# A two-layer graph network step on one core: the first norm moved to the transposed layout, with means spread through DRAM

**Trace summary.** How to read it: one execution, slowest core, us unless ns; L and a number is a source line. 1 busy time by engine, 2 the same in 40 slices (tenths; PEclk the granted TensorE clock), 3 DMA queues, 4 the chain that set the end, 5 groups by cost and what they waited for, 6 DMA issues and landing times.

```text
span 630.4 us, 21351 instructions
## 1 busy us (share of the span) xinstructions
PE 605.4 (96%) x5554; PEld 563.7 (89%) x5554; DVE 536.5 (85%) x2149; ACT 534.0 (85%) x1606; POOL 457.6 (73%) x1000
## 2 busy tenths in 40 slices
PE   7688999999999999999999999999999999999986
PEld 6587899999999999999999999999999999998764
DVE  4778899898998888899888899998889899897762
ACT  3237999888989898898989888998988898988994
POOL 3336887877777787777778777777787877776672
PEclk8989999999999999999999999999999999999989
DMA  5146566666665565666555665655566665544550
GB/s 200 68 98 179 143 175 154 174 153 154 177 155 148 152 167 150 166 167 157 151 150 158 157 175 150 165 150 151 152 169 161 152 166 155 152 120 124 135 118 35
DMA packets 50997, 94.30 MB, mean 150 GB/s; under 512 B 9233, under 2 KB 9234, under 8 KB 50962
## 3 DMA queue, kind: packets, MB, share of 16 engines
q1 hardware_dynamic: 50962, 93.89, 57.2%
HBM read 26.74 MB, written 8.39 MB: 56 GB/s over the span
## 4 chain that ended last, share of the span: by engine, by line
PE 87%; DVE 4%; ACT 4%; issue 2%; SPq 1%; DMA 1%; POOL 1%; POOLq 0%; DVEq 0%; ACTq 0%
PE ps_front L304 48%; PE ps_t L313 17%; PE ps_s L331 9%; PE ps_ctx L353 9%; PE ps_front L313 4%; ACT probs L491 2%; SPq L238 1%; DVE y L611 1%; DVE stats L595 0%; DMA adjq_sb<-adjq 0%; POOL probs L804 0%; DMA mask<-adjq_sb 0%; DVE ctxt_lo L743 0%; DVE masked L624 0%; DVE nbr_in_lo L717 0%
## 5 line engine op out<-in xcount | busy, mean ns | idle before, releaser
L804 POOL TENSOR_SCALAR probs<-probs,inv_sum 128x256 f32<-128x256 f32 x512 | 243.3, 488 | 34.6 <-DVE inv_sum L634 34.3
L491 ACT ACTIVATE probs<-masked,neg_max 128x256 f32<-128x256 f32 x512 | 258.1, 516 | 4.6 <-POOL neg_max L795 4.2
L624 DVE CUSTOM_DVE_ANT_0 masked<-ps_s,mask 128x256 f32<-128x256 f32 x512 | 194.5, 418 | 34.9 <-PE ps_s L331 31.2
L313 PE MATMUL ps_t<-ident,probs 128*128 128x128 f32 x1024 | 134.9, 274 | 1.9 <-ACT attn_t_last L506 1.0
L313 PEld LDWEIGHTS ps_t<-ident,probs 128*128 128x128 f32 x1024 | 116.3, 141 | 3.3 <-POOL probs L804 2.4
L331 PE MATMUL ps_s<-kq_stack 96*128 96x256 f32 x512 | 114.8, 306 | 2.6 <-DMA kq_stack<-kq 1.9
L795 POOL TENSOR_SCALAR neg_max<-row_max 128x2 f32<-128x2 f32 x256 | 56.1, 223 | 74.5 <-DVE row_max L624 42.1
L491 ACT ACTIVATION_READ_ACCUMULATOR probs<-masked,neg_max 128x1 f32 x512 | 105.6, 206 | 0.0
L506 ACT ACTIVATE attn_t_first<-ps_t 128x512 f32<-128x512 f32 x128 | 75.8, 592 | 33.6 <-PE ps_t L313 33.6
L331 PEld LDWEIGHTS ps_s<-kq_stack 96*128 96x128 f32 x512 | 78.4, 191 | 4.6 <-DVE row_max L624 3.3
L506 ACT ACTIVATE attn_t_last<-ps_t 128x512 f32<-128x512 f32 x128 | 78.3, 613 | 0.5 <-PE ps_t L313 0.5
(11 more groups left out here) (78 smaller groups left out, 1564.1 us busy)
## 6 DMA issues: line engine op xcount, KB each, us to landing
kq_stack<-kq SPq DMA_DIRECT2D x384, 128.0 KB, 2.4
x_sb<-x SPq DMA_DIRECT2D x32, 256.0 KB, 2.7
adjt_sb<-adjt SPq DMA_DIRECT2D x32, 256.0 KB, 2.8
adjq_sb<-adjq SPq DMA_DIRECT2D x32, 256.0 KB, 2.7
mask<-adjq_sb SPq DMA_DIRECT2D x32, 256.0 KB, 2.3
out<-out_sb SPq DMA_DIRECT2D x32, 256.0 KB, 2.7
w_raw<-w SPq DMA_DIRECT2D x2, 256.0 KB, 3.5
w_raw<-wq SPq DMA_DIRECT2D x1, 256.0 KB, 4.8
```

The source lines that it names most:

```text
L313: last = nc.tensor.transpose(dst[:, f, t * P:t * P + P], src[:, t, f * P:f * P + P], ident[:, :])
L491: last = nc.scalar.activation(probs[p][:, t, :], masked[p][:, t, :], ACT.Exp, bias=neg_max[:, p, t:t + 1], scale=SCALE2, accum_out=row_sum ...
L624: last = v.tensor_tensor_reduce(out=masked[p][:, t, :], in0=ps_s[g % 2][:, t, :], in1=mask[m][:, t, :], scale=1.0, scalar=LOWEST, op0=ALU. ...
L804: last = gp.tensor_scalar(probs[p][:, t, :], probs[p][:, t, :], inv_sum[:, p, t:t + 1], 0.0, ALU.mult, ALU.add)
```

**Old kernel.**

| | before |
|---|---|
| time, three runs | 633.24 us median (630.3 to 634.48) |
| profiled execution | 632.49 us, its span 630.4 us |
| TensorE (PE) busy | 605.4 us (96%) |
| VectorE (DVE) busy | 536.5 us (85%) |
| ScalarE (ACT) busy | 534.0 us (85%) |
| GpSimd (POOL) busy | 457.6 us (73%) |
| chain that ended last | PE 87%, DVE 4%, ACT 4%, issue 2% |
| DMA | 94.30 MB, mean 150 GB/s, queue 1 at 57.2% of 16 engines |

**Task.**

```python
# x, adj: (32, 256, 256) fp32; 8 heads of 32; adj has a diagonal and about 1% other entries, all >= 0
def _layernorm(x, axis=-1, eps=1e-05):
    m = jnp.mean(x, axis=axis, keepdims=True)
    v = jnp.var(x, axis=axis, keepdims=True)
    return (x - m) / jnp.sqrt(v + eps)

h = jnp.maximum(_layernorm(x), 0.0)                       # norm 1
agg = einsum('bij,bjf->bif', adj, h) / maximum(sum(adj, -1), 1e-6)
x = x + relu(concat([h, agg], 2) @ W.T)                   # layer 0

h = jnp.maximum(_layernorm(x), 0.0)                       # norm 2
q, k, v = h @ Wq.T + bq, h @ Wk.T + bk, h @ Wv.T + bv     # split in 8 heads
scores = q @ k.T * 32**-0.5 * (adj + adj)
x = x + (softmax(scores) @ v) @ Wo.T + bo                 # layer 1
```

**Change tried.** The host also lays out x transposed (`xt`: features on partitions, nodes along the row), and the kernel loads it for each batch. The means of a batch's nodes, one for each partition in `mv1`, are written to a small DRAM buffer and read back spread over all partitions; VectorE subtracts them from `xt_sb` in place, and the relu parts are taken from there. The scale 1/sqrt(var) is left out of h, as it is positive: it is multiplied into the rows of the transposed adjacency (GpSimd, two more 128x256 operations) and into `self_part` (ScalarE, two 128x256 activations in place of one 128x512). `y1`, its two scaling operations on VectorE and its four transposes on TensorE go. `xt_sb`, `mean_wide` and `mean_dram` are single buffers, and the two transfers of the means, with the waits on them, sit in the sync engine's queue between the stack transfers of heads 0, 1 and 2. The order in which the first iterations do their work is otherwise the same.

```diff
--- before.py
+++ after.py
@@ -81,7 +81,7 @@
     return dram[i[0] * 2 + i[1]]
 
 
-def build(nc, x, adjq, adjt, w0, wq, wk, wv, wo, bq, bk, bv, bo, out):
+def build(nc, x, xt, adjq, adjt, w0, wq, wk, wv, wo, bq, bk, bv, bo, out):
     B = x.shape[0]
     assert B % 2 == 0 and B >= 16 and N == 2 * P and F == 2 * P
 
@@ -119,7 +119,9 @@
         mv1, mv2 = sb("mv1", [P, T, 2]), sb("mv2", [P, T, 2])
         var1, var2 = sb("var1", [P, T]), sb("var2", [P, T])
         rstd1, rstd2 = sb("rstd1", [P, T]), sb("rstd2", [P, T])
-        y1, y2 = sb("y1", [P, T, F]), sb("y2", [P, T, F])
+        y2 = sb("y2", [P, T, F])
+        xt_sb, mean_wide = sb("xt_sb", [P, T, N]), sb("mean_wide", [P, N])
+        mean_dram = nc.dram_tensor("mean_dram", (T, P), F32, kind="Internal").ap()
         at = (sb("at_hi", [P, T, N], F32R), sb("at_lo", [P, T, N], F32R))
         h1t = (sb("h1t_hi", [P, T, N], F32R), sb("h1t_lo", [P, T, N], F32R))
         nbr_in = (sb("nbr_in_hi", [P, T, F], F32R), sb("nbr_in_lo", [P, T, F], F32R))
@@ -173,9 +175,11 @@
         s_ctx_hi, s_ctx_lo = sem("s_ctx_hi"), sem("s_ctx_lo")
         s_out, s_added = sem("s_out"), sem("s_added")
         s_stats1, s_mv1, s_var1 = sem("s_stats1"), sem("s_mv1"), sem("s_var1")
-        s_rstd1, s_y1 = sem("s_rstd1"), sem("s_y1")
+        s_rstd1, s_centred = sem("s_rstd1"), sem("s_centred")
+        s_xt, s_mean_out, s_mean_wide = sems("s_xt"), sems("s_mean_out"), sems("s_mean_wide")
+        s_at_scaled = sem("s_at_scaled")
         s_at_hi, s_at_lo = sem("s_at_hi"), sem("s_at_lo")
-        s_y1t, s_h1t_hi, s_h1t_lo = sem("s_y1t"), sem("s_h1t_hi"), sem("s_h1t_lo")
+        s_h1t_hi, s_h1t_lo = sem("s_h1t_hi"), sem("s_h1t_lo")
         s_nbr_in, s_nbr_in_hi, s_nbr_in_lo = sem("s_nbr_in"), sem("s_nbr_in_hi"), sem("s_nbr_in_lo")
         s_self, s_self_copied = sem("s_self"), sem("s_self_copied")
         s_nbr = sem("s_nbr")
@@ -260,6 +264,9 @@
                     wait_count(sp, s_x1, m, 1, -1)
                     pass_waits(sp, s_passed)
                     sp.dma_start(x_sb[m[1] % 2][:, :, :], batch_of(x, m)).then_inc(s_x[m[1] % 2], 16)
+                    wait_count(sp, s_h1t_lo, m, 1, 0)
+                    pass_waits(sp, s_passed)
+                    sp.dma_start(xt_sb[:, :, :], batch_of(xt, m)).then_inc(s_xt[m[1] % 2], 16)
                     if at_start(m, 0):
                         load_first_layer()
                     wait_count(sp, s_at_lo, m, 1, -1)
@@ -277,8 +284,31 @@
                     for s_part in (s_q_hi, s_q_lo, s_k_hi, s_k_lo):
                         wait_count(sp, s_part, m, 1, 1)
                         pass_waits(sp, s_passed)
-                    for j in range(G):
-                        stack(m, j)
+                    stack(m, 0)
+                if there(i, 4):
+                    m = shifted(i, 4)
+
+                    wait_count(sp, s_mv1, m, 1, 1)
+                    pass_waits(sp, s_passed)
+                    if there(m, -1):
+                        wait_dma(sp, s_mean_wide, shifted(m, -1))
+                        pass_waits(sp, s_passed)
+                    sp.dma_start(mean_dram.rearrange("t q -> q t"), mv1[:, :, 0],
+                                 allow_slow_non_contiguous=True).then_inc(s_mean_out[m[1] % 2], 16)
+                if there(i, 1):
+                    stack(shifted(i, 1), 1)
+                if there(i, 4):
+                    m = shifted(i, 4)
+
+                    wait_dma(sp, s_mean_out, m)
+                    pass_waits(sp, s_passed)
+                    wait_count(sp, s_centred, m, 1, 0)
+                    pass_waits(sp, s_passed)
+                    sp.dma_start(mean_wide[:, :], mean_dram.rearrange("t q -> (t q)").unsqueeze(0).to_broadcast([P, N]))\
+                      .then_inc(s_mean_wide[m[1] % 2], 16)
+                if there(i, 1):
+                    for j in (2, 3):
+                        stack(shifted(i, 1), j)
                 if there(i, 2):
                     m = shifted(i, 2)
 
@@ -378,28 +408,18 @@
                         m = shifted(i, 2)
 
                         wait_count(pe, s_y2, m, 1, 1)
-                        bank_read(pe, (s_k_lo, shifted(m, -1)),
-                                      (s_h1t_lo, shifted(m, 1)),
-                                      (s_h2t_lo, shifted(m, -1)))
+                        bank_read(pe, (s_k_lo, shifted(m, -1)))
                         transposed(ps_front[2], y2).then_inc(s_y2t, 1)
-                    if g == 6 and there(i, 4):
-                        m = shifted(i, 4)
-
-                        wait_count(pe, s_y1, m, 1, 1)
-                        bank_read(pe, (s_h2t_lo, shifted(m, -2)),
-                                      (s_h1t_lo, shifted(m, -1)))
-                        transposed(ps_front[2], y1).then_inc(s_y1t, 1)
-                        if at_start(m, 0):
-                            warm(WARM_PRODUCT)
-                        if at_start(m, 1):
-                            warm(WARM_SECOND)
+                    if g == 6 and at_start(i, -4):
+                        warm(WARM_PRODUCT)
+                    if g == 6 and at_start(i, -3):
+                        warm(WARM_SECOND)
                     if head_there(i, g + 2):
                         scores(i, g + 2)
                     if g == 0 and there(i, 1):
                         m = shifted(i, 1)
 
                         wait_count(pe, s_h2t_lo, m, 1, 1)
-                        bank_read(pe, (s_h1t_lo, shifted(m, 2)), (s_h2t_lo, m))
                         product(ps_front[2], W, h2t, first_s=WK).then_inc(s_k, 1)
                     if g == 0 and there(i, 3):
                         m = shifted(i, 3)
@@ -536,8 +556,11 @@
 
                         wait_count(act, s_self, m, 1, 1)
                         wait_count(act, s_l0_sum, m, 1, 0)
-                        nc.scalar.activation(self_part[:, :, :], ps_front[0][:, :, :], copy)\
-                          .then_inc(s_self_copied, 1)
+                        wait_count(act, s_rstd1, m, 1, 1)
+                        for t in range(T):
+                            last = nc.scalar.activation(self_part[:, t, :], ps_front[0][:, t, :], ACT.Identity,
+                                                        scale=rstd1[:, t:t + 1])
+                        last.then_inc(s_self_copied, 1)
                         if at_start(m, 0):
                             act.wait_ge(s_w_qk, 16 * 4)
                             rounded_weights(WQ, WV)
@@ -576,9 +599,9 @@
                     if g == 7 and there(i, 4):
                         m = shifted(i, 4)
 
-                        wait_count(act, s_y1t, m, 1, 1)
+                        wait_count(act, s_centred, m, 1, 1)
                         wait_count(act, s_nbr_in, m, 1, 0)
-                        nc.scalar.activation(h1t[0][:, :, :], ps_front[2][:, :, :], ACT.Relu)\
+                        nc.scalar.activation(h1t[0][:, :, :], xt_sb[:, :, :], ACT.Relu)\
                           .then_inc(s_h1t_hi, 1)
                     if head_there(i, g):
                         exponentials(i, g)
@@ -636,7 +659,7 @@
             def h1t_remainder(m):
 
                 wait_count(dve, s_h1t_hi, m, 1, 1)
-                v.scalar_tensor_tensor(h1t[1][:, :, :], ps_front[2][:, :, :], 0.0, f32(h1t[0][:, :, :]),
+                v.scalar_tensor_tensor(h1t[1][:, :, :], xt_sb[:, :, :], 0.0, f32(h1t[0][:, :, :]),
                                        ALU.max, ALU.subtract).then_inc(s_h1t_lo, 1)
 
             def iteration(i):
@@ -708,9 +731,14 @@
 
                         wait_dma(dve, s_x, m)
                         wait_count(dve, s_rstd1, m, 1, 0)
-                        wait_count(dve, s_y1, m, 1, 0)
+                        if there(m, -1):
+                            wait_dma(dve, s_mean_out, shifted(m, -1))
                         statistics(m, x_sb[m[1] % 2], stats1, mv1, s_stats1, s_mv1)
-                    if g == 3 and there(i, 3):
+                    if g in (4, 5) and head_there(i, g - 1):
+                        inverse_sums(i, g - 1)
+                    if g == 5 and at_start(i, -4):
+                        weight_remainders(W0 + T, WQ, 1)
+                    if g == 4 and there(i, 3):
                         m = shifted(i, 3)
 
                         wait_count(dve, s_nbr_in_hi, m, 1, 1)
@@ -718,16 +746,6 @@
                          .then_inc(s_nbr_in_lo, 1)
                         if at_start(m, 1):
                             weight_remainders(WV, WO + T, 4)
-                    if g in (4, 5) and head_there(i, g - 1):
-                        inverse_sums(i, g - 1)
-                    if g == 5 and at_start(i, -4):
-                        weight_remainders(W0 + T, WQ, 1)
-                    if g == 5 and there(i, 4):
-                        m = shifted(i, 4)
-
-                        wait_count(dve, s_rstd1, m, 1, 1)
-                        wait_count(dve, s_y1t, m, 1, 0)
```

(24 more changed lines are left out.)

**Outcome.** Change in run time: +45.0%.

| | before | after |
|---|---|---|
| time | 633.62 us median (630.3 to 634.48) | 917.87 us median (915.44 to 919.7) |
| ratio | | 1.450 (95% interval 1.443 to 1.456) |
| span of the profiled execution | 630.4 us | 917.9 us |
| PE busy | 605.4 us (96%) | 685.0 us (75%) |
| median landing of the stack transfers | 2.4 us | 4.3 us |

The page of the changed kernel: busy tenths and the granted clock of TensorE (PEclk, in tenths of 2.4 GHz) in 40 slices, then the chain that ended last, then the DMA issues (count, KB each, median us to landing).

A forecast was written before the change was run, and what follows sets the result against it. The prediction took TensorE to bound the steady part: 633.2 us less 10 for the steady iterations plus 6 for the fill gave 629 us, 8 times in 10 between 619 and 643.

The forecast's parts named there:

- the price of the round trip: Steady iteration, sync queue: two transfers of the means at 2.3 to 2.4 us each, with issues about 5.5 us.
- a slot of 5.9 us: Steady iteration: time from means ready (312.31) to VectorE's subtraction ahead of the masked scores (318.2); the transfers barely fit.
- The way to end slower: Sync queue waits for means every iteration; subtraction and stacks 1 us too late: about 655 us; chance of slower 0.22.
- The 10 us of the steady part: 28 steady iterations: four transposes gone, 0.43 us each iteration, 12 us in all; 80 to 100% counted, likeliest 10 us.
- The fill, for a fast round trip: First four batches: nothing hides the round trip between statistics and product; costs 4 to 8 us, likeliest 6.

**Why the prediction was wrong.**

**The main cause.** The change takes 1.45 times as long (917.9 against 633.6 us; 251 us of it in 28 steady iterations, 36 in the fill) because the means of each batch are written to DRAM as 256 pieces of 4 bytes side by side in 1 KB, and this write takes 8.2 us to land. With the write made one row of 1 KB, out of one partition, and all else kept, the kernel took 651.2 us. With the same 256 pieces out of the same 128 partitions put 512 bytes apart, it took 659.3 us and they landed within about 2.5 us. So it is shown that the place of the pieces, side by side, makes the cost; neither the count of pieces nor a round trip through DRAM is the cause. The Trainium skill (DMA: Bandwidth & Descriptors, Specifications) says that below 512 bytes a transfer is done as read-modify-write. By itself this does not tell the two writes apart, as the pieces of both are of 4 bytes; that read-modify-writes of the same bytes wait for each other is a guess, and no run here shows the inner step. The same page (Rules for kernel authors) says that a non-contiguous last dimension lowers to one descriptor per element. The trace agrees: 18961 packets under 512 bytes against 9745 without the means' transfers, 288 more for each batch, of which 256 fit the elements and 32 the two more transfers, as the one load of x transposed had brought 16 a batch (9233 to 9745).

**The step that failed: the price of the round trip.** I took two transfers at the median landing of the big ones, 2.3 to 2.4 us each, and 5.5 us with their issues, for a slot of 5.9 us. It took 13.5 us: 8.2 for the write and 5.1 for the read back. Those medians belong to transfers in packets of 2 KB and more. The diff itself flagged the write as non-contiguous, and I priced it by its bytes and not by its pieces. The slot itself was counted rightly: with the means written as one row the read back was issued 2.4 us after the write and landed in 3.2 us, 5.6 us in all, and an iteration took 18.66 us, no longer than the 18.83 of the kernel without the transfers.

**The read back was mis-sized too.** It landed in 5.1 us, and the stack transfers rose from 2.4 to 4.3 us. With the read taken from other rows both fell (2.6 and 2.5 us) and the kernel took 812.6 us; with the means written as a row, the same read landed in 3.2 us. With the stacks issued ahead of the read they landed in 2.4 us, and the mask's transfer right behind it took 4.5 us. So reading the 1 KB that has just been written in small pieces is slow, and it delays what is queued behind it.

**The way to end slower was named, its size missed ninefold.** I wrote that the sync queue could stand still for the means and bring the subtraction and the stacks of heads 2 and 3 1 us too late in each iteration, for 655 us. Both came late, and an iteration grew by 9.0 us (18.20 to 27.17). Two paths leave the same write: the sync queue, held in order at the wait, and VectorE, held in order at the subtraction. With the stacks issued ahead of the wait the kernel still took 866.0 us, since the other path ends within 2 us of the first: an iteration fell by 1.8 us. The slot of 5.9 us does not help once it is overrun: the late scores delay the products, those delay k, and the next statistics stand behind k on VectorE, so the overrun closes into a loop. In that loop TensorE is idle for 5.3 us and then works at a granted clock of 0.50, 24 products in 5.12 us (213 ns each), where 24 would have passed in 2.8 us in the kernel before. The prediction had no term for that. Of the 9.0 us, 7.6 are the round trip beyond its slot (13.5 less 5.9); how much of the rest is the clock, no run takes apart.

**The 10 us of the steady part did not exist.** I counted 0.43 us an iteration for TensorE's four transposes and held that the other engines could follow, as ScalarE had 1.7 us idle and GpSimd over 3, and VectorE traded one operation for a like one. With the means' transfers left out, the kernel took 651.3 us, ratio 1.031 (1.028 to 1.034), and an iteration 18.83 us against 18.20: the rest of the change loses 0.63 us in each iteration, 18 us over the steady part, where I had counted a gain. (The period of 18.39 us that I read off one pair of rows also lies above the mean of 18.20.) I judged GpSimd by its idle sum of 3 us an iteration and not by place. Its 0.94 us of scaling stands in order ahead of the negative maxima of head 6, in the stretch where it has no gap, and ScalarE's exponentials then waited 1.8 us an iteration. Another 0.4 us came in the same stretch: GpSimd's `at_hi` (the high part of the adjacency), started just behind VectorE's new subtraction, took 1.05 us instead of 0.62. With the scaling left out as well, the kernel took 637.5 us and 18.32 us an iteration, and `at_hi` 0.62 us again.

**What is left, 0.12 us an iteration above before although four transposes are gone,** I read in the traces only. VectorE's subtraction reads two SBUF tensors, and it took 1.81 us where it started together with GpSimd's 1.29 us `at_lo` (the low part of the adjacency), against 0.69 us elsewhere; with the scaling kept, it was the low part of h that took 1.14 us, as it stood beside `at_lo`, where it had taken 0.68 us from PSUM. The Trainium skill (SBUF — State Buffer, SBUF: two separate sides) says that VectorE and GpSimd share a port pair which the one that starts first holds for its whole instruction, also for a VectorE operation with two SBUF inputs where the GpSimd operation reads SBUF. The trace agrees with it: 1.81 is near 0.69 plus most of 1.29, and with VectorE first `at_hi`'s 1.05 is near 0.62 plus most of 0.69. No run took this overlap away, so its share in the 0.12 us and in the missing 0.43 us is argued and not shown.

It has a rival that I had overlooked. The change also moved VectorE's `nbr_in_lo` (the low part of layer 0's neighbour input) one head later, and TensorE's weight load behind it waits 0.59 us an iteration with the scaling left out, where it stood idle 0.41 us before; the weight loads of the transposes wait another 0.30 us for GpSimd's scaled probabilities, a wait of 2.4 us in the whole run before. Together that is 0.5 of the 0.55 us between 18.32 us and the 17.77 that four transposes less would leave of 18.20. No run put `nbr_in_lo` back. Nor did one take away ScalarE's two scaled copies or the loads of x transposed, or measure the four transposes alone: how the 0.55 us divides stays open.

**What held.** The fill, for a fast round trip: I put 6 us on it for a round trip of some 5 us. With the means written as one row, the steady part began 7.0 us later than before, and 1.1 us later without any transfer of the means, so 6 us are the round trip; with the real write it began 36 us later, by the same cause as the rest, and there this term failed as well. The end of the run did not change (64.0 and 64.3 us).

**What to carry to other kernels.**

Price a transfer by its pieces and by where they fall, not by its bytes: a 1 KB write in 4-byte pieces side by side took 8.2 us where one row had landed within 2.4 us of its issue. Before a wait goes into an in-order queue, list all that stands behind it in that queue and on the engine that will use the result, and ask whether an overrun comes back as a loop in the next iteration. Idle time counts only at the place where the new operation stands; over 3 us idle in an iteration did not hold 0.94 us ahead of a value that another engine was waiting for. And read the diff for operations that only change their place, as `nbr_in_lo` did here.

**What the hardware showed beyond the expected.**

- 256 writes of 4 bytes to one KB of DRAM: 8.2 us. To places 512 bytes apart: within about 2.5 us.
- A 128 KB read of a KB just written that way: 5.1 us, with 5.33 us for the stack transfer behind it. The same read of a KB written as one row: 3.2 us.
- A VectorE operation of two SBUF inputs (128x512 fp32), started beside a GpSimd operation of two SBUF inputs (1.29 us): 1.81 us; in the changed kernel, where that operation did not overlap it, 0.69 us. The other way round, a GpSimd operation with one SBUF input (128x512), started 0.12 us behind the VectorE operation: 1.05 us, where it took 0.62 us before.
- After 5.3 us without work TensorE ran at a granted clock of 0.50 for the next 5.9 us, though busy all that time, and then at 0.98.
